# Transformer layer on eight cores: input tiles loaded beside the V weights, four V outputs held open in four banks, and attention filler in quarters

## The chip, the cores and the metric

The kernel runs as one launch on the eight cores of one Trainium2 chip. Each core has its own engines: TensorE (PE, its weight loads shown as PEld), VectorE (DVE), ScalarE (ACT), GpSimd (POOL) and SyncE (SP). The metric is the device time in microseconds of the slowest core; lower is better. There are two kinds of core: the even ones (role 0) own the first 9 blocks of 128 tokens of a sequence, the odd ones (role 1) the last 7. Two cores share one sequence of 2048 tokens.

## The reference

For x of shape (4, 2048, 2048), with 16 heads of 128:

```
h  = layernorm(x)
Q  = (h Wq^T + bq) * 128**-0.25 ;  K = (h Wk^T + bk) * 128**-0.25 ;  V = h Wv^T + bv
x1 = x + softmax(causal(Q K^T)) V Wo^T + bo
g  = layernorm(x1)
y  = x1 + down( silu(gate(g)) * up(g) )        # int weights minus 128, one scale per output row; hidden size 5632
```

## The kernel before

**Work of a core.** An even core normalizes and projects token tiles 0 to 8 (nt=9), an odd core tiles 0 to 15 (nt=16), since its queries attend to every earlier token. Then come attention over 16 heads, the output projection, and the gated feed-forward part with its weights streamed from memory. All matmuls are bf16. Nothing passes between cores.

**The front.** For each tile i of 128 tokens SP loads 1 MB of x into one of four buffers (`load_x`, buffer i % 4). DVE takes the statistics (L592, L593, L597), ACT the standard deviation (`act_std`, L860), DVE the reciprocal (L606) and the normalized bf16 tile (L610). PE transposes it in 16 pieces into banks 4 and 5 (`pe_transpose_tile`, L988), and ACT copies the two banks to the transposed activations (`act_ln_out`, L872). Then PE projects (L1034): an output is 16 matmuls, over 16 chunks of 128 input features, into bank 6 or 7 in turn, and ACT copies it out (`act_proj`: V L886, K L880, Q L883). V has one output of 512 columns for each tile and block of four heads; K has one for each 3 tiles (even cores, 384 columns) or 4 tiles (odd, 512 columns) of one head; Q is similar (384 or 448 columns). `fa[i]` lists the outputs that follow the transposes of tile i, and `pj` numbers all outputs in this order. Before output n starts, PE waits until output n-2, which was in the same bank, has been copied out.

**The start of the front.** SP issues x tiles 0 and 1, and GpSimd the V weights of heads 0 to 3 in four quarters of 1 MB each (read as f32, written as 0.5 MB of bf16). Tiles 2 and 3 are issued by SP only after the third quarter has landed (L412). From tile 4 on a tile also waits for the normalization of the tile that had its buffer (L414). The K weights of head 0 are issued by GpSimd once tile 4 has landed, the Q weights once tile 6 has. PE transposes tiles 0 and 1 and then runs V outputs 0 and 1 side by side, a quarter of the weights at a time. DVE's order is tile 0, 1, 2 (each statistics, then normalization), statistics of 3, statistics of 4, normalization of 3, statistics of 5, normalization of 4, and so on.

**Attention.** A head is cut into slots: 7 on an odd core, one for each query tile. In slot k PE computes the scores (`pe_s`, L1076 and the mask L1078) into banks 0 to 3; DVE takes the maximum (L617), ACT the exponential (L893), DVE scales. PE waits with the scores of the next slot until the exponential is done. In each slot there are two places ("positions") where PE is given filler, ahead of the two parts of the transposes of the slot before (`pe_tr`, L1093, which wait for DVE's copy L645): projections of later heads, and in the last head the output projection's first part (L1051). `fill_b` cuts each filler output into two halves and spreads them evenly over the positions of a head. The attention outputs themselves are at L1110.

**Order.** Every engine runs a list written out in the source; semaphores alone tie them together.

## Time and profile before

| what | value |
| --- | --- |
| median of 3 runs | 1708.64 us (1707.43 to 2020.01) |
| the profiled execution | 1709.04 us |
| its span, slowest core (core 7, odd) | 1707.5 us |
| spans of the odd cores 1, 3, 5, 7 | 1701.6, 1700.8, 1702.9, 1707.5 us |
| spans of the even cores 0, 2, 4, 6 | 1698.0, 1697.9, 1698.8, 1699.3 us |
| core 7: PE busy | 1652.4 us, 97% of the span |
| core 7: DVE, ACT, POOL busy | 994.8, 603.6, 112.7 us |
| core 7: start of the first scores (end of the front) | 129.35 us |
| core 0: start of the first scores | 91.11 us |

The profile is one execution, the same one for all cores. Times in a core's views count from its first instruction. "Idle" in brackets behind an instruction is the time in which its engine stood still before it, with what ended it. Matmuls are pipelined, so a start-to-start distance says more than one matmul's duration.

### The profile page before, as it was taken

To read this page: it belongs to the slowest core of one execution; us is meant where nothing else is said; L and a number is where in the kernel's file an instruction comes from. 1 tells how busy PE (TensorE), PEld (TensorE's weight loads), DVE (VectorE), ACT (ScalarE), POOL (GpSimd) and SP (SyncE) were. 2 spreads that over 40 slices of the span, in tenths; PEclk is the share of its full clock that TensorE was granted. 3 is DMA by queue.
4 is the path that set the end of the run, shared out by engine and by line. 5 is a ranking of instruction groups with operands and counts; after the bars stand their busy time and mean duration, and the time that the engine had idled before them with its cause. 6 is when DMAs were issued, how large, how long until landed. Compare 5 with 4: busy or idle time off the path is not lost.

```text
span 1707.5 us, 25940 instructions; the slowest of 8 cores (1697.9 to 1707.5 us)
## 1 busy us (share of the span) xinstructions
PE 1652.4 (97%) x9504; PEld 850.3 (50%) x9504; DVE 994.8 (58%) x1391; ACT 603.6 (35%) x702; POOL 112.7 (7%) x165
## 2 busy tenths in 40 slices
PE   2999999999999999999889999999999999999998
PEld 1554555555555555555444545555555554444444
DVE  4745555555555555556745678888888886133211
ACT  1544343443344433334320435555555553000000
POOL 0000000000000000000042000000011000000000
PEclk8999999999999999999999999999999999999999
DMA  9625111031111401041383665555555565997810
GB/s 230 195 63 98 19 20 26 15 73 26 25 26 26 75 13 26 13 74 26 93 209 77 219 107 99 99 99 99 99 99 99 99 99 87 177 194 173 189 51 32
DMA packets 39347, 152.37 MB, mean 89 GB/s; under 512 B 4912, under 2 KB 4912, under 8 KB 33712
## 3 DMA queue, kind: packets, MB, share of 16 engines
q0 software_dynamic: 22608, 103.29, 35.2%
q1 hardware_dynamic: 16608, 47.33, 8.5%
q8 instruction: 83, 1.36, 0.3%
q14 instruction: 48, 0.39, 0.1%
HBM read 239.21 MB, written 14.68 MB: 149 GB/s over the span
## 4 chain that ended last, share of the span: by engine, by line
PE 92%; DVE 3%; issue 2%; DMA 2%; ACT 1%; DVEq 0%; POOL 0%; ACTq 0%; SPq 0%; POOLq 0%
PE PS L1034 30%; PE PS L1201 26%; PE PS L1243 16%; PE PS L1110 5%; PE PS L1134 4%; PE PS L1076 4%; PE PS L1093 4%; DVE SM L617 2%; PE PS L1166 1%; DMA AR<-wvp 1%; PE PS L988 1%; PE PS L1051 1%; ACT AR L893 1%; DMA AR<-x 0%; PE PS L1078 0%
## 5 line engine op out<-in xcount | busy, mean ns | idle before, releaser
L1034 PE MATMUL PS<-AR 128*128 128x512 bf16 (+1 forms) x2560 | 581.0, 377 | 7.4 <-ACT AR L872 7.4
L1201 PE MATMUL PS<-AR 128*128 128x448 bf16 x2352 | 445.2, 352 | 1.5 <-DVE AR L838 1.2
L1034 PEld LDWEIGHTS PS<-AR 128*128 128x128 bf16 x2560 | 242.9, 99 | 257.5 <-issue 16.1
L1201 PEld LDWEIGHTS PS<-AR 128*128 128x128 bf16 x2352 | 230.0, 98 | 216.7 <-issue 2.3
L893 ACT ACTIVATE AR<-PS,SM 128x2048 bf16<-128x2048 f32 (+6 forms) x112 | 184.5, 1648 | 311.1 <-DVE SM L617 311.1
L1243 PE MATMUL PS<-AR 128*128 128x512 bf16 x1232 | 266.1, 379 | 0.0
L617 DVE TENSOR_REDUCE SM<-PS 128x1 f32<-128x2048 f32 (+6 forms) x112 | 211.7, 1890 | 89.6 <-PE PS L1078 85.8
L645 DVE COPY AR<-PS 128x1024 bf16<-128x1024 bf16 x224 | 132.1, 590 | 161.9 <-PE PS L1093 161.4
L1243 PEld LDWEIGHTS PS<-AR 128*128 128x128 bf16 x1232 | 120.5, 98 | 145.3
L943 ACT ACTIVATE AR<-AR,SM 128x2048 bf16<-128x2048 bf16 x82 | 159.2, 1991 | 0.0
L1093 PEld LDWEIGHTS PS<-IDT,AR 128*128 128x128 bf16 x1456 | 99.7, 98 | 58.3 <-issue 11.0
L1093 PE MATMUL PS<-IDT,AR 128*128 128x128 bf16 x1456 | 118.3, 219 | 7.5 <-DVE AR L645 7.5
L948 ACT ACTIVATE AR<-PS 128x448 f32<-128x448 f32 x84 | 45.7, 544 | 213.2 <-PE PS L1201 212.0
L1076 PE MATMUL PS<-AR 128*128 128x512 bf16 (+3 forms) x400 | 97.0, 360 | 7.0 <-ACT AR L893 5.4
L780 DVE TENSOR_TENSOR PS<-PS,AR 128x512 f32<-128x512 f32 x28 | 19.5, 698 | 142.3 <-PE PS L1243 142.3
L1110 PE MATMUL PS<-AR 128*128 128x512 bf16 (+1 forms) x448 | 84.0, 339 | 0.5 <-issue 0.2
L629 DVE TENSOR_SCALAR AR<-AR,SM 128x2048 bf16<-128x2048 bf16 (+6 forms) x112 | 73.2, 653 | 13.1 <-DVE SM L626 1.4
L1134 PE MATMUL PS<-AR 128*128 128x512 bf16 x350 | 76.4, 379 | 1.1 <-ACT AR L901 1.1
L886 ACT ACTIVATE AR<-PS 128x512 bf16<-128x512 f32 x64 | 38.1, 595 | 81.9 <-PE PS L1034 81.9
L1110 PEld LDWEIGHTS PS<-AR 128*128 128x128 bf16 x448 | 42.4, 98 | 37.1 <-issue 0.9
L626 DVE RECIPROCAL SM<-SM 128x1 f32<-128x1 f32 x112 | 18.0, 160 | 72.5 <-ACT AR L893 72.5
L1134 PEld LDWEIGHTS PS<-AR 128*128 128x128 bf16 x350 | 34.0, 98 | 41.4 <-issue 1.3
(70 smaller groups left out, 1090.9 us busy)
## 6 DMA issues: line engine op xcount, KB each, us to landing
AR<-wgp POOLq DMA_DIRECT2D x44, 512.0 KB, 6.6
AR<-wup POOLq DMA_DIRECT2D x44, 512.0 KB, 6.9
AR<-x SPq DMA_DIRECT2D x16, 1024.0 KB, 6.4
AR<-wdp POOLq DMA_DIRECT2D x8, 1408.0 KB, 33.3
AR<-wvp POOLq DMA_DIRECT2D x16, 512.0 KB, 9.4
AR<-wkp POOLq DMA_DIRECT2D x16, 512.0 KB, 5.1
AR<-wqp POOLq DMA_DIRECT2D x16, 512.0 KB, 5.3
AR<-wop POOLq DMA_DIRECT2D x4, 2048.0 KB, 13.8
```

The lines of the kernel that those rows point to most:

```text
L617: v.reduce_max(neg_max(k, i), psf[:, c0:c0 + r.width(j)], axis=AX.X, negate=True).then_inc(s_mx, 1)
L629: v.tensor_scalar_mul(p, p, row_rcp(k, i)).then_inc(s_sc, 1)
L645: v.tensor_copy(dst, src).then_inc(p_ev, 1)
L893: a.activation(m.pb[k % 2][:, c0:c0 + w], psf[:, c0:c0 + w], AF.Exp, bias=neg_max(k, i), scale=1.0, accum_out=row_sum(k, i)).then_inc(s_ex, 1)
L943: a.activation(w, w, AF.Identity, bias=sm(41)).then_inc(wr_cv[row], 1)
L1034: mm = t.matmul(out, lhs, rhs, start=(c == 0), stop=(c == NCH - 1))
L1076: t.matmul(psf[:, a0:a1], q, m.kb[h % 2][:, a0 - c0:a1 - c0], start=True, stop=a1 < c1)
L1093: mm = t.transpose(bank16(4)[:, col * 128:(col + 1) * 128], m.pb[k % 2][:, c0 + kt * 128:c0 + (kt + 1) * 128], IDT.ap())
L1110: mm = t.matmul(bank(5)[:, q0:gw], m.vt[h // 4 % 2][:, v0:v0 + 128], m.pt[g][:, kt * gw + q0:(kt + 1) * gw], start=(kt == 0), stop=(kt == ...
L1134: mm = t.matmul(bank(o_bank(n)), m.at[:, c0:c0 + 128], m.wo[dm][:, c * 512:(c + 1) * 512], start=(c == c1), stop=(c == NCH - 1))
L1201: mm = t.matmul(ring(j)[:, 0:r.hw], w[:, c * 128:(c + 1) * 128], h[:, c, :], start=(c == 0), stop=(c == 7))
L1243: mm = t.matmul(ring(j), m.a[k][:, tt * 128:(tt + 1) * 128], m.wd[dm % 2][p][:, (k - k0) * 512:(k - k0 + 1) * 512], start=(k == 0), stop=( ...
```

## The change

- SP no longer waits for the third V quarter: tiles 2 and 3 are issued as soon as SP reaches them. GpSimd issues the K weights of head 0 when tile 3 has landed (tile 4 before).
- V outputs 0 to 3 have four banks (6, 7, 0, 1) and are open together. PE's order is: transposes 0, quarter 0 of V0, transposes 1, quarter 1 of V0, quarters 0 and 1 of V1, transposes 2, quarters 0 and 1 of V2, quarter 2 of V0, V1 and V2, transposes 3, quarters 0 to 2 of V3, quarter 3 of V0 to V3. Then from tile 4 on `fa` goes on, with K part 0 at tile 4 and V4 at tile 5.
- ACT runs one square root early, which brings its table in ahead of tile 0, and takes the standard deviations of tiles 1 to 4 after the copies of tiles 0 to 3.
- Role has a new field `cut`: 2 on even cores (as before), 4 on odd ones. On odd cores each filler output of attention is cut into four pieces.

```diff
-            units = [(f, half) for f in fs for half in range(2)]
+            units = [(f, piece) for f in fs for piece in range(self.cut)]
...
-         fa=[[], [("v", 0, 0), ("v", 0, 1)], [], [("v", 0, 2)], [("v", 0, 3)], [("v", 0, 4)],
-             [("v", 0, 5), ("k", 0, 0)], [("v", 0, 6)], [("v", 0, 7), ("k", 0, 1)], [("v", 0, 8)], [("v", 0, 9)],
+         fa=[[], [], [], [("v", 0, 0), ("v", 0, 1), ("v", 0, 2), ("v", 0, 3)], [("k", 0, 0)], [("v", 0, 4)],
+             [("v", 0, 5)], [("v", 0, 6)], [("v", 0, 7), ("k", 0, 1)], [("v", 0, 8)], [("v", 0, 9)],
...
+        def proj_bank(n):
+            return n - 2 if n in (2, 3) else 6 + n % 2
...
             for i in range(2, r.nt):
-                if i == 2:
-                    s.wait_ge(wvl[2], 16)
                 if i >= 4:
                     s.wait_ge(ln_nm, i - 3)
                 load_x(s, m, i)
...
-            g.wait_ge(xl[0], 32)
+            g.wait_ge(xl[3], 16)
             load_wk(g, m, 0)
...
             a.wait_ge(eps_set, 2)
+            a.activation(sm(42), sm(40), AF.Sqrt, bias=sm(40))
             act_std(a, 0)
-            act_std(a, 1)
             for i in range(r.nt):
-                if 1 <= i < r.nt - 1:
+                if 4 <= i < r.nt - 1:
                     act_std(a, i + 1)
                 act_ln_out(a, r, m, i)
-                if i == 6:
+                if i < 4:
+                    act_std(a, i + 1)
+                if i == 4:
                     a.wait_ge(bqk_set, 2)
...
-            if half == 0:
-                if n >= 2:
-                    t.wait_ge(pj_ev, n - 1)
+            if piece == 0:
+                if n >= 4:
+                    t.wait_ge(pj_ev, {4: 1, 5: 2}.get(n, n - 1))
...
             t.wait_ge(c_id, 16)
+
+            def v_quarters(i, qa, qb):
+                pe_proj_chunks(t, r, m, ("v", 0, i), 4 * qa, 4 * qb)
+
             pe_transpose_tile(t, m, 0)
+            t.wait_ge(ln_ev, 2)
+            v_quarters(0, 0, 1)
             pe_transpose_tile(t, m, 1)
-
-            t.wait_ge(ln_ev, 2)
-            pe_proj_chunks(t, r, m, ("v", 0, 0), 0, 4)
+            v_quarters(0, 1, 2)
             t.wait_ge(ln_ev, 4)
-            for q in range(4):
-                if q:
-                    pe_proj_chunks(t, r, m, ("v", 0, 0), 4 * q, 4 * q + 4)
-                pe_proj_chunks(t, r, m, ("v", 0, 1), 4 * q, 4 * q + 4)
-            for i in range(2, r.nt):
+            v_quarters(1, 0, 2)
+            pe_transpose_tile(t, m, 2)
+            t.wait_ge(ln_ev, 6)
+            v_quarters(2, 0, 2)
+            for i in range(3):
+                v_quarters(i, 2, 3)
+            pe_transpose_tile(t, m, 3)
+            t.wait_ge(ln_ev, 8)
+            v_quarters(3, 0, 3)
+            for i in range(4):
+                v_quarters(i, 3, 4)
+            for i in range(4, r.nt):
                 pe_transpose_tile(t, m, i)
                 for f in r.fa[i]:
-                    pe_proj_half(t, r, m, f, 0)
-                    pe_proj_half(t, r, m, f, 1)
+                    for piece in range(r.cut):
+                        pe_proj_piece(t, r, m, f, piece)
```

## Rows read from the trace of the kernel before

**Rows 1.** Spans and granted TensorE clock of each core.

```profile
core 0: 1698.0 us, clock 0.995
...
core 3: 1700.8 us, clock 0.997
...
core 6: 1699.3 us, clock 0.998
core 7: 1707.5 us, clock 0.994
```

**Rows 2.** The page of core 7: the chain by engine.

```profile
PE 92%; DVE 3%; issue 2%; DMA 2%; ACT 1%; DVEq 0%; POOL 0%; ACTq 0%; SPq 0%; POOLq 0%
```

**Rows 3.** Core 7, order of time, 12 to 50 us: start, length, engine, line, operation.

```profile
30.44 1.88 DVE L592 BATCH_NORM_STATS2 BNS<-AR 128x6 f32<-128x512 f32 x3 [5.77 <-DMA AR<-x]
...
34.11 1.35 DVE L610 TENSOR_SCALAR AR<-AR,SM 128x2048 bf16<-128x2048 f32 x1 [0.18 <-DVE SM L606]
...
35.64 9.08 PE L1034 MATMUL PS<-AR 128*128 128x512 bf16 x28 [7.36 <-ACT AR L872]
...
44.55 1.06 PE L988 MATMUL PS<-IDT,AR 128*128 128x128 bf16 x16
...
45.49 1.93 ACT L872 ACTIVATE AR<-PS 128x1024 bf16<-128x1024 bf16 x2
```

**Rows 4.** Cores 7, 3 and 6, chain of waits, 40 to 60 us: tile 5's transposes; one output.

```profile
54.93 3.45 PE PS L1034 x16
58.38 0.89 PE PS L988 x16
...
53.35 0.89 PE PS L988 x16
...
55.90 0.89 PE PS L988 x16
```

**Rows 5.** Core 7: SP's waits, 0 to 60 us, and order of time, 12 to 54 us.

```profile
SPq L412 <- DMA AR<-wvp: 10.8, 1, 10.8
...
22.25 1.58 SPq L407 DMA_DIRECT2D AR<-x  x2
```

**Rows 6.** Core 0, order of time, 0 to 130 us: landings of tiles 1 and 4.

```profile
15.70 1.88 DVE L592 BATCH_NORM_STATS2 BNS<-AR 128x6 f32<-128x512 f32 x3 [2.93 <-DMA AR<-x]
...
35.50 0.53 POOL L468 DMA_DIRECT2D AR<-wkp  x1 [31.66 <-DMA AR<-x]
```

**Rows 7.** Core 0, DMA queues (packets, MB, share): 6:9, 9:12, 15:18, 33:36 and 0:15 us.

```profile
q1 hardware_dynamic: 57, 0.37, 44.2%
...
q1 hardware_dynamic: 54, 0.44, 49.8%
q0 software_dynamic: 50, 0.20, 47.7%
...
q0 software_dynamic: 144, 0.52, 106.9%
...
q1 hardware_dynamic: 137, 1.01, 100.9%
...
q0 software_dynamic: 214, 0.81, 39.3%
```

**Rows 8.** Core 7, PE in order of time: first slots, then heads 12 to 15.

```profile
136.41 1.15 PE L1076 MATMUL PS<-AR 128*128 128x512 bf16 x4 [2.52 <-ACT AR L893]
...
137.46 5.11 PE L1034 MATMUL PS<-AR 128*128 128x512 bf16 x16
...
756.43 0.27 PE L1093 MATMUL PS<-IDT,AR 128*128 128x128 bf16 x2 [0.97 <-DVE AR L645]
```

**Rows 9.** Core 7, chain of waits, then order of time: slot 2 of head 0.

```profile
146.00 3.45 PE PS L1034 x16
...
149.97 0.68 ACT L880 ACTIVATE AR<-PS,BKS 128x512 bf16<-128x512 f32 x1
```

**Rows 10.** Core 0, PE in order of time, 130 to 400 us: wait for a bank.

```profile
138.13 2.76 PE L1034 MATMUL PS<-AR 128*128 128x384 bf16 x16 [1.43 <-ACT AR L880]
```

More of the change, by code:

```diff
@@ L43 @@
     dparts: list
+    cut: int
     def __post_init__(self):
@@ L148, in ends @@
     def ends(self, k, pos):
-        return [f for f, half in self.fb[k][pos] if half]
+        return [f for f, piece in self.fb[k][pos] if piece == self.cut - 1]
 ROLES = [
@@ L156 @@
          vshare=[2, 2, 2, 2, 1, 3, 2, 2, 2, 3, 2, 2, 2, 0, 0],
-         fa=[[], [("v", 0, 0), ("v", 0, 1)], [], [("v", 0, 2)], [("v", 0, 3)], [("v", 0, 4)],
-             [("v", 0, 5), ("k", 0, 0)], [("v", 0, 6), ("k", 0, 1)],
+         fa=[[], [], [], [("v", 0, 0), ("v", 0, 1), ("v", 0, 2), ("v", 0, 3)], [("k", 0, 0)], [("v", 0, 4)],
+             [("v", 0, 5)], [("v", 0, 6), ("k", 0, 1)],
              [("v", 0, 7), ("q", 0, 0), ("q", 0, 1), ("k", 0, 2), ("q", 0, 2), ("v", 0, 8)]],
-         hw=384, dparts=[0, 8, 18, 31, 44]),
+         hw=384, dparts=[0, 8, 18, 31, 44], cut=2),
     Role(first=9, no=7, nt=16, kw=512, qw=448,
@@ L163 @@
          vshare=[4, 3, 3, 3, 3, 4, 4, 4, 4, 4, 4, 4, 4, 0, 0],
-         fa=[[], [("v", 0, 0), ("v", 0, 1)], [], [("v", 0, 2)], [("v", 0, 3)], [("v", 0, 4)],
[1 row of a table removed]
+         fa=[[], [], [], [("v", 0, 0), ("v", 0, 1), ("v", 0, 2), ("v", 0, 3)], [("k", 0, 0)], [("v", 0, 4)],
[1 row of a table added]
              [("v", 0, 10)], [("v", 0, 11), ("k", 0, 2)], [("v", 0, 12)], [("v", 0, 13), ("q", 0, 0)],
              [("v", 0, 14), ("k", 0, 3), ("q", 0, 1), ("v", 0, 15)]],
-         hw=448, dparts=[0, 12, 22, 33, 44]),
+         hw=448, dparts=[0, 12, 22, 33, 44], cut=4),
 ]
@@ L877, in act_proj @@
             a.wait_ge(pj_mm, n + 1)
-            src = bank(6 + n % 2)
+            src = bank(proj_bank(n))
             if kind == "k":
@@ L990, in pe_transpose_tile, with pe_proj_piece @@
                 mm.then_inc(ln_tr, 1)
-        def pe_proj_half(t, r, m, f, half):
+        def pe_proj_piece(t, r, m, f, piece):
             kind, h, part = f
             n = r.pj[f]
-            if half == 0:
-                if n >= 2:
-                    t.wait_ge(pj_ev, n - 1)
+            if piece == 0:
+                if n >= 4:
+                    t.wait_ge(pj_ev, {4: 1, 5: 2}.get(n, n - 1))
                 if kind == "k":
@@ L1010, in pe_proj_half @@
                         t.wait_ge(ln_ev, 2 * (part + 1))
-            pe_proj_chunks(t, r, m, f, 8 * half, 8 * half + 8)
+            pe_proj_chunks(t, r, m, f, NCH * piece // r.cut, NCH * (piece + 1) // r.cut)
         def pe_proj_chunks(t, r, m, f, ca, cb):
@@ L1017, in pe_proj_chunks @@
                 if kind == "k":
-                    out = bank(6 + n % 2)[:, 0:r.kw]
+                    out = bank(proj_bank(n))[:, 0:r.kw]
                     lhs = m.wk[:, c * 128:(c + 1) * 128]
@@ L1022, in pe_proj_chunks @@
                 elif kind == "q":
-                    out = bank(6 + n % 2)[:, 0:r.qw]
+                    out = bank(proj_bank(n))[:, 0:r.qw]
                     lhs = m.wq[:, c * 128:(c + 1) * 128]
@@ L1029, in pe_proj_chunks @@
                         t.wait_ge(wvl[c // 4], 16 * (h + 1))
-                    out = bank(6 + n % 2)
+                    out = bank(proj_bank(n))
                     c0 = c * r.all + part * 128
@@ L1036, in pe_proj_chunks, with pe_o_part_piece @@
                 mm.then_inc(pj_mm, 1)
-        def pe_o_part_half(t, r, m, tt, half):
+        def pe_o_part_piece(t, r, m, tt, piece):
             n = r.npj + tt
-            if half == 0:
+            if piece == 0:
                 if tt == 0:
@@ L1048, in pe_o_part_half @@
                     t.wait_ge(o_ev, tt - 1)
-            for c in range(OH // 2 * half, OH // 2 * (half + 1)):
+            for c in range(OH * piece // r.cut, OH * (piece + 1) // r.cut):
                 c0 = c * r.own + tt * 128
@@ L1052, in pe_o_part_half @@
                               start=(c == 0), stop=(c == OH - 1))
-            if half:
+            if piece == r.cut - 1:
                 mm.then_inc(o_mm, 1)
         def pe_fill(t, r, m, units):
-            for f, half in units:
+            for f, piece in units:
                 if f[0] == "o":
-                    pe_o_part_half(t, r, m, f[2], half)
+                    pe_o_part_piece(t, r, m, f[2], piece)
                 else:
-                    pe_proj_half(t, r, m, f, half)
+                    pe_proj_piece(t, r, m, f, piece)
         def pe_s(t, r, m, k):
@@ L1249, in pe_share @@
             t.wait_ge(c_id, 16)
+            def v_quarters(i, qa, qb):
+                pe_proj_chunks(t, r, m, ("v", 0, i), 4 * qa, 4 * qb)
             pe_transpose_tile(t, m, 0)
+            t.wait_ge(ln_ev, 2)
+            v_quarters(0, 0, 1)
             pe_transpose_tile(t, m, 1)
-            t.wait_ge(ln_ev, 2)
-            pe_proj_chunks(t, r, m, ("v", 0, 0), 0, 4)
+            v_quarters(0, 1, 2)
             t.wait_ge(ln_ev, 4)
-            for q in range(4):
-                if q:
-                    pe_proj_chunks(t, r, m, ("v", 0, 0), 4 * q, 4 * q + 4)
-                pe_proj_chunks(t, r, m, ("v", 0, 1), 4 * q, 4 * q + 4)
-            for i in range(2, r.nt):
+            v_quarters(1, 0, 2)
[10 more added lines that the diff above has]
+            for i in range(4, r.nt):
                 pe_transpose_tile(t, m, i)
                 for f in r.fa[i]:
-                    pe_proj_half(t, r, m, f, 0)
-                    pe_proj_half(t, r, m, f, 1)
+                    for piece in range(r.cut):
+                        pe_proj_piece(t, r, m, f, piece)
             t.wait_ge(c_msk, 16)
```

## The prediction

> **What bounds the kernel now.** I read four views in this order. First the spans of the cores [rows 1]: the odd core 7 ends last at 1707.5 us, the odd cores 1, 3 and 5 at 1701 to 1703, the even ones at 1698 to 1699. The edit of the attention filler reaches odd cores alone, so both kinds must be followed and the later one counts. Second the chain of core 7 [rows 2]: TensorE carries 92% of it. Time is won only where PE stands still or runs at half clock. Third the order of time of the front [rows 3]: PE stands still for 7.36 us before the second part of V0 and V1, because x tile 2 lands only as DVE has waited 5.77 us for it, and then the 28 matmuls take 9.08 us, against 28 x 3.45/16 = 6.0 us at full clock [rows 3, 4]. From tile 5 on PE runs without a gap. Fourth PE's waits in attention: a handful of about 1 us in heads 12 to 15 and one of 2.52 us in the first slot [rows 8].
>
> So a core's front can be compared at one point: V0 to V3 and the transposes of tiles 0 to 3 done, all the rest of PE's work still ahead and gapless. Before, that point is the start of tile 5's transposes less the 0.89 us of tile 4's: 58.38 - 0.9 = 57.5 on core 7, 53.35 - 0.9 = 52.5 on core 3, 55.90 - 0.9 = 55.0 on core 6 [rows 4].
>
> **The change, part by part.**
>
> *Tiles 2 and 3 freed.* The wait removed lasts 10.8 us and ends at 22.2 us, so SP reaches it only at about 11.4 us [rows 5]: that is when tile 2 is issued, not at 2 us. Tile 1 is then still on its way; it lands at 15.7 us [rows 6]. With both queues busy, 3 us move 0.44 MB of x and 0.20 MB of V weights; alone they move 1.01 and 0.52 MB [rows 7]. A tile of 1.05 MB beside the V weights therefore takes 1.05/0.44 x 3 = 7.2 us: tile 2 lands at 22.9, tile 3 at 30.1, tile 4 at 37.3 us. The V weights (2.10 MB written, 0.81 MB of them by 15 us [rows 7]) need 1.29/0.20 x 3 = 19.4 us more and end near 35; the K weights, now issued at tile 3's landing, follow and go on sharing. Tile 4 landed at 35.5 us before [rows 6], so it comes about 2 us later, though tiles 2 and 3 come earlier. Bounds for tile 4: both streams at their rates alone, 15.7 + 3.15/1.01 x 3 + 1.29/0.52 x 3 = 32.5 us; and the poorer shared rate, 0.37 MB in 3 us, 15.7 + 3 x 8.5 = 41.2 us [rows 7]. I take 37.3, from the window in which both queues were full.
>
> *What tile 4 gates.* DVE does tile 4's statistics before it normalizes tile 3. From a landing to the end of a normalization took 34.11 + 1.35 - 30.44 = 5.0 us [rows 3]; without the hop to ACT, which for tile 3 is already done, 4.6, and 0.25 to PE: 4.85 us. Transposes and copies: 45.49 + 1.93 - 44.55 = 2.9 us [rows 3]. Behind them stand 12 matmuls of V3 and 16 of the last quarters, 28 x 0.216 = 6.0 us [rows 4]. The comparison point comes 13.8 us after tile 4's landing, at 51.1 us. Everything ahead of it (the 36 matmuls of V0 to V2's first three quarters, even at half clock with 0.43 us each, and three transposes) is done by about 39 to 40 us, under tile 4. Gain at the point: 6.4 us on core 7, 1.4 on core 3, 3.9 on core 6; with 51.1 for every core.
>
> *After the point.* DVE's normalization of tile 5 waits for ACT's standard deviation, which is now queued behind the copies of V0 to V3. It comes about 3.2 us after V3 ends, under tile 4's transposes and K part 0, 0.9 + 3.45 us on odd cores and about 0.9 + 2.6 on even ones: cover of 0.3 to 1.1 us. I cost it at nothing; without the cover each us is a us of PE. The K weights, issued near 30 us, land by 43 and are wanted at 52: nothing. The bank waits of outputs 4 and 5 are for copies of V0 and V1: nothing. BQ and BK are small loads behind tile 3 on SP, as before. The early square root takes ACT's table load off tile 0's path, but tile 4's landing doesn't move with it: nothing.
>
> *Quarters in attention, odd cores.* In slot 0 the filler grows from 4 quarters to 5, which fills 0.86 of the 2.52 us [rows 8]. The 16 matmuls behind that wait took 5.11 us on core 7 against 3.45 at full clock: with the shorter stand I expect the clock to hold, about 1.5 us (cores 3, 5 and 7; core 1 had no drop). The first position of heads 13, 14 and 15 had no filler and now gets a quarter: three waits for DVE's copy go, 0.97, 0.97 and 1.19 us long (of the three the first stands in [rows 8]). In head 15's slots 1 to 4, where the maximum and the exponential set the pace, filler falls from 14 quarters to 13: minus 0.75. Sum 3.3 us, 4.8 where the clock had dropped.
>
> **The sum.** Core 7: 1707.5 - 6.4 - 4.8 = 1696.3. Core 3: 1700.8 - 1.4 - 4.8 = 1694.6. Core 6: 1699.3 - 3.9 = 1695.4; core 0, where tile 5's transposes began at 54.8 and the point was 53.9, 1698.0 - 2.8 = 1695.2. All cores end within 2 us, near 1696. The profiled execution took 1709.04 us, 1.5 more than its span, and stands 0.4 above the median of 1708.64. Predicted: 1696.3 + 1.5 = 1697.8, said as 1698 us, 0.6% faster. Own range: tile 4 at 32.5 us gives about 1693; at 41.2 core 6 stays at 1699.3 and core 7 at 1700.2, and with no gain in attention core 7 at 1705: 1693 to 1704.
>
> **Rivals.**
>
> 1. *The bytes are one pool, and the front gains nothing* (0.18). The DMA engines were full from 5 us on, and the last tile that matters lands after all the same bytes. If tile 4 lands at 40 us, the point comes at 54; if PE, after its stand before tile 3's transposes, then runs the 28 matmuls as in rows 3 (9.08 us), at 57. Core 6 then loses 2 us and ends at 1701.3, core 7 keeps 0.5 of its front and the 3.3 of attention and ends at 1703.7: 1705, between 1703 and 1707. For it: tile 4 at 35.5 before, 37.3 after. Against it: V's last quarters now need only 28 matmuls behind it. The Trainium skill, DMA: Bandwidth & Descriptors, "Issuing engines are not separate DMA queues", says that transfers of all issuers run on the same 16 engines and interleave; by that rule the change moves no byte sooner in sum, and the trace agrees, with both rates falling when both queues are busy [rows 7].
> 2. *The front gains more* (0.12): tile 4 lands at 33 and the clock stays full: the point at 47, core 6 at 1691.3, core 7 at 1692: about 1692.
> 3. *Slower: PE waits for a bank in attention* (0.08). In the nine heads with four V outputs, K part 2 ends in the first position of slot 2 and Q part 0, which takes the same bank, now begins in the second, with two quarters between. ACT copies K part 2 only after slot 2's exponential: on core 7 the copy ended at 149.97 + 0.68 = 150.65, and PE would arrive at 146.0 + 5 x 0.86 + 0.45 = 150.8 [rows 9]. The margin is 0.1 us. It decides as soon as the chain of maximum and exponential is longer by more than that. Such a wait costs 1.43 us on the even cores [rows 10]; nine of them and the loss of the other attention gains make core 7 1707.5 - 6.4 + 12.9 = 1714: about 1715.
> 4. *The change doesn't do what it says*: tile 2 is free of the V weights only from 11.4 us; that is in the sum already.
>
> **How the numbers follow.** 0.62 for the forecast, 0.18, 0.12 and 0.08 for the rivals. The range 1690 to 1708 takes in the forecast, rivals 1 and 2, and leaves out rival 3 and some tails. About 2% (34 us) is what a measurement of this kernel can tell from no change; no case reaches it: 0.98 within it, 0.01 on each side.
>
> **What would show it.** In the changed kernel: tile 2's load issued at 11 to 12 us; tile 3's at once behind; GpSimd's K weights at 29 to 31 us; DVE's statistics of tile 4 at 37; tile 3's transposes at 41 to 43; tile 4's transposes at about 51 on all cores; PE gapless from there; slot 1's wait at 1.7 us with the clock full; no waits at the first positions of heads 13 to 15; all cores within 3 us. The prediction is wrong if tile 4 lands past 41 us, if PE waits for DVE between tiles 5 and 8, if PE waits for ACT L880 or L883 in attention on odd cores, or if half clock covers the 28 matmuls.

## The result, and the profile after

The changed kernel takes 1700.76 us (median of six executions), the kernel before 1709.0 us beside it. In some executions of every kernel the cores of one die are granted a lower clock and the time is some per cent longer; the ratios and all that follows leave these out, and the two medians are then 1700.5 and 1708.6 us. The ratio is 0.9956, 95% interval 0.9943 to 0.9969: 7.5 us faster, 8.1 by these medians. The forecast was 1698 us and 11 us of gain. Of the two terms of that gain the front came as forecast on core 7 and smaller on the other cores, and attention did not come as forecast on any.

The spans of the cores after the change (us from first to last instruction, mean granted clock of TensorE):

```profile
core 0: 1697.7 us, clock 0.995
core 1: 1698.0 us, clock 0.998
...
core 3: 1698.9 us, clock 0.997
...
core 6: 1697.0 us, clock 0.996
core 7: 1697.7 us, clock 0.998
```

Core 7, alone at the end in the profiled execution before, gained 9.8 us [rows 1], the other odd cores 1.9 to 4.0, the even ones 0.3 to 3.2. All eight now end within 3.3 us of each other, and **this is what the experiments below have to be read by**: whoever speeds up only the even or only the odd cores doesn't move the time.

The front of core 0, an even one, in order of time (start, length, engine, line, operation; in brackets the idle time ahead and what ended it):

```profile
2.00 10.28 SPq L411 DMA_DIRECT2D AR<-x  x3
...
23.54 1.88 DVE L594 BATCH_NORM_STATS2 BNS<-AR 128x6 f32<-128x512 f32 x3 [2.88 <-DMA AR<-x]
...
36.91 1.88 DVE L594 BATCH_NORM_STATS2 BNS<-AR 128x6 f32<-128x512 f32 x3 [4.25 <-DMA AR<-x]
...
39.96 1.35 DVE L612 TENSOR_SCALAR AR<-AR,SM 128x2048 bf16<-128x2048 f32 x1 [0.18 <-DVE SM L608]
...
41.56 1.05 PE L992 MATMUL PS<-IDT,AR 128*128 128x128 bf16 x16 [3.28 <-DVE AR L612]
...
44.35 8.76 PE L1038 MATMUL PS<-AR 128*128 128x512 bf16 x28 [1.73 <-ACT AR L874]
...
52.95 1.06 PE L992 MATMUL PS<-IDT,AR 128*128 128x128 bf16 x16
```

The first row is SP: three issues, for tile 1 at 2.0 us and for tiles 2 and 3 at its end. Tile 2 lands at 23.5, tile 4 at 36.9 us. DVE does tile 4's statistics first, then normalizes tile 3 at 39.96; PE, idle for 3.28 us, transposes it at 41.56, then runs the 28 matmuls that were left of V and reaches tile 4's transposes, the comparison point of the prediction, at 52.95.

Core 7 over the same stretch:

```profile
1.98 16.89 SPq L411 DMA_DIRECT2D AR<-x  x3
...
27.45 1.88 DVE L594 BATCH_NORM_STATS2 BNS<-AR 128x6 f32<-128x512 f32 x3 [4.90 <-DMA AR<-x]
...
35.13 1.81 DVE L594 BATCH_NORM_STATS2 BNS<-AR 128x6 f32<-128x512 f32 x3
...
35.91 6.11 PE L1038 MATMUL PS<-AR 128*128 128x512 bf16 x20 [1.33 <-ACT AR L874]
...
38.31 1.35 DVE L612 TENSOR_SCALAR AR<-AR,SM 128x2048 bf16<-128x2048 f32 x1 [0.39 <-DVE SM L608]
...
41.85 1.06 PE L992 MATMUL PS<-IDT,AR 128*128 128x128 bf16 x16
...
44.64 6.20 PE L1038 MATMUL PS<-AR 128*128 128x512 bf16 x28 [1.73 <-ACT AR L874]
...
50.68 1.06 PE L992 MATMUL PS<-IDT,AR 128*128 128x128 bf16 x16
```

Three things differ from core 0. SP's third issue ends at 18.87 instead of 12.28 us, so tile 2 lands at 27.4, 4 us later. The transposes of tile 3 carry no bracket: they waited for no data, though normalized x was ready at 39.7, because PE was busy with 20 matmuls until 41.85. And the 28 matmuls take 6.20 us, full clock, where core 0 needs 8.76. Before, this point stood at 57.5 us on core 7 by the chain view of [rows 4], and at 57.3 in the order of time used here.

Attention on core 7:

```profile
129.76 0.97 PE L1080 MATMUL PS<-AR 128*128 128x512 bf16 x4 [1.66 <-ACT AR L895]
...
140.55 2.95 PE L1038 MATMUL PS<-AR 128*128 128x512 bf16 x12
...
141.65 0.68 ACT L882 ACTIVATE AR<-PS,BKS 128x512 bf16<-128x512 f32 x1
...
770.35 0.81 PE L1080 MATMUL PS<-AR 128*128 128x512 bf16 x3 [0.74 <-ACT AR L895]
```

Slot 1's wait is 1.66 us, as forecast, where it was 2.52 [rows 8]. But 12 matmuls of Q part 0 take 2.95 us instead of 2.65: one of them starts 0.52 us after the one before it, where 0.22 is usual, because the bank is free only when ACT has copied K part 2 (141.65 + 0.68 = 142.33), and about 0.25 us more pass until PE starts. Late in attention, in head 13, there is a wait for the exponential (0.74) that was not there before.

For what follows the time of a core is cut at two instructions: its **front end** is the start of its first scores (L1080), and its **attention** is the time from there to the first product of the feed-forward (L1205), so that it takes in the output projection too. What comes after is the same in both kernels (715.7 to 715.9 us on odd cores). On the odd cores, in us:

```
            front end, before -> after    attention, before -> after    span
core 1        126.94 -> 123.05               858.99 -> 859.27           -3.6
core 3        124.32 -> 123.86               860.74 -> 859.26           -1.9
core 5        126.17 -> 123.94               860.79 -> 859.28           -4.0
core 7        129.35 -> 122.71               862.41 -> 859.26           -9.8
```

Even cores, front end: 91.11 -> 90.28, 90.91 -> 87.02, 91.62 -> 88.37, 92.18 -> 89.81. Core 7's 9.8 us are 6.6 in the front and 3.2 in attention. But core 1, the one odd core without a clock drop in attention before, has 0.3 us more there than it had. The 1.5 on cores 3 and 5 is one stretch at half clock after slot 0 that is gone, less those 0.3 us; on core 7 a second stretch, at 867 us, is gone as well.

### The profile page after: what moved, and what is told of

Read it like the earlier page. It is cut to its first block, busy times and chain, and to the rows that moved or that the text cites. A ratio compares the mean times of both kernels' runs of the same rounds, so it can differ in the third digit from the quotient of the medians.

```text
span 1698.9 us, 25938 instructions; the slowest of 8 cores (1695.6 to 1698.9 us)
## 1 busy us (share of the span) xinstructions
PE 1649.3 (97%) x9504; PEld 847.1 (50%) x9504; DVE 996.4 (59%) x1391; ACT 603.5 (36%) x703; POOL 114.2 (7%) x165
## 4 chain that ended last, share of the span: by engine, by line
PE 92%; DVE 3%; issue 3%; ACT 1%; DMA 1%; SPq 1%; DVEq 0%; ACTq 0%
PE PS L1038 30%; PE PS L1205 26%; PE PS L1247 16%; PE PS L1114 5%; PE PS L1138 4%; PE PS L1080 4%; PE PS L1097 4%; DVE SM L619 2%; PE PS L1170 1%; PE PS L992 1%; ACT AR L895 1%; DMA AR<-x 1%; SPq L1324 0%; PE PS L1082 0%; PE PS L1055 0%
## 5 line engine op out<-in xcount | busy, mean ns | idle before, releaser
L1205 PE MATMUL PS<-AR 128*128 128x448 bf16 x2352 | 445.2, 352 | 1.5 <-DVE AR L840 1.2
L1205 PEld LDWEIGHTS PS<-AR 128*128 128x128 bf16 x2352 | 230.0, 98 | 216.7 <-issue 2.3
L1097 PEld LDWEIGHTS PS<-IDT,AR 128*128 128x128 bf16 x1456 | 99.1, 98 | 57.5 <-issue 11.1
L1080 PE MATMUL PS<-AR 128*128 128x512 bf16 (+3 forms) x400 | 96.9, 360 | 7.2 <-ACT AR L895 5.7
L1114 PEld LDWEIGHTS PS<-AR 128*128 128x128 bf16 x448 | 42.4, 98 | 37.1 <-issue 0.9
```

The costliest lines, as they stand in the source:

```text
L1080: t.matmul(psf[:, a0:a1], q, m.kb[h % 2][:, a0 - c0:a1 - c0], start=True, stop=a1 < c1)
L1097: mm = t.transpose(bank16(4)[:, col * 128:(col + 1) * 128], m.pb[k % 2][:, c0 + kt * 128:c0 + (kt + 1) * 128], IDT.ap())
L1114: mm = t.matmul(bank(5)[:, q0:gw], m.vt[h // 4 % 2][:, v0:v0 + 128], m.pt[g][:, kt * gw + q0:(kt + 1) * gw], start=(kt == 0), stop=(kt == ...
L1205: mm = t.matmul(ring(j)[:, 0:r.hw], w[:, c * 128:(c + 1) * 128], h[:, c, :], start=(c == 0), stop=(c == 7))
```

## The experiments

Each kernel was timed in five rounds beside the kernel before, on one chip with those sent with it; a line "before" heads each such group. "Time" is a median. "Front end" gives the means of the front ends of the four even and the four odd cores, "last" the longest span of either kind, both from one profiled execution, as is "attention". "Mean span" is the mean of a kind's four spans over all executions; its standard error is 0.1 to 0.5 us.

```
kernel            time    ratio to before [95%]     front end     last         mean span      attention
                                                    even   odd    even   odd    even   odd     odd cores
before          1708.6    1                         91.5  126.7  1699.3 1707.5                 859.0-862.4
changed         1700.5    0.9956 [0.9943, 0.9969]   88.9  123.4  1697.7 1698.9  1696.5 1698.3  859.3
before          1708.1                                                          1699.4 1704.4
undo_quarters   1702.7    0.9971 [0.996, 0.9981]    87.9  123.4  1697.9 1698.6  1696.2 1699.5  858.7-860.4
quarters_alone  1705.4    0.9984 [0.9975, 0.9994]   91.7  128.7  1700.0 1707.3  1698.9 1702.5  859.0-859.3
norm3_first     1701.7    0.9963 [0.995, 0.9976]    84.9  124.1  1693.9 1699.9  1693.0 1699.0  859.0-859.3
v_wait_back     1702.3    0.9966 [0.9953, 0.9979]   90.0  124.7  1699.2 1700.7  1697.9 1699.5  859.0-859.2
before          1709.2                                                          1699.4 1705.1
x_free_alone    1707.9    0.9991 [0.9982, 1.0]      85.9  125.9  1696.3 1706.5  1694.5 1704.3  860.7-862.4
hoist_x2        1702.9    0.9967 [0.9954, 0.998]    90.1  123.7  1699.9 1699.4  1698.2 1699.1  859.0-859.3
evac_first      1700.7    0.9953 [0.9939, 0.9968]   88.6  123.2  1698.7 1695.9  1697.2 1695.7  856.3
combo           1698.3    0.9938 [0.9925, 0.995]    86.6  119.9  1696.7 1694.9  1694.1 1692.4  856.3
before          1709.9                                                          1699.8 1705.6
norm3_evac      1698.8    0.9933 [0.992, 0.9946]    85.8  124.2  1696.7 1697.6  1693.7 1696.1  856.2
norm3_evac_swap 1697.6    0.9929 [0.9916, 0.9942]   86.9  119.9  1695.5 1695.8  1691.7 1695.0  856.2
norm3_evac_wk   1698.9    0.9934 [0.9919, 0.9949]   84.2  124.4  1693.1 1698.2  1692.9 1696.2  856.2-856.3
```

Before and quarters_alone have the same front and differ by 2.0 us in its odd mean: that is the scatter of a front from one execution to the next. Differences of the front ends below 2 us are not read as effects here.

### undo_quarters and quarters_alone: what the quarters in attention do

The changed kernel with `cut=2` for the odd cores (the new front stays):

```diff
-         hw=448, dparts=[0, 12, 22, 33, 44], cut=4),
+         hw=448, dparts=[0, 12, 22, 33, 44], cut=2),
```

> The changed kernel with the attention filler of odd cores cut in halves again; the front stays as changed. Theory A: the quarters gain almost nothing, because in each of the nine heads with four V outputs PE waits 0.3 us for a bank inside the first matmuls of Q part 0 (2.7 us in all), which eats what the quarters save elsewhere. Then from the first scores to the start of head 15 an odd core without a clock drop takes 700.2 us (the kernel before) against 701.2 in the changed one, and the time is 1700 to 1702 us, within 1.5 us of the changed kernel; the gaps of 0.52 us inside the projections vanish. Rival B: the quarters are worth their 3.3 us as predicted, and something in the new front costs it; then this kernel is 3 us slower, near 1704.

And the kernel before with `cut=4` for its odd cores, the old front unchanged:

> The kernel before with the attention filler of odd cores cut in quarters and nothing else. Theory A (each of nine heads pays 0.3 us for a bank wait): from the first scores to head 15 it takes 701.2 us instead of 700.2, less the clock drop of about 1.7 us after slot 0 that three of the four odd cores show in the kernel before; the time is within 2 us of the kernel before, 1707 to 1710. Rival B (quarters gain as predicted): 1704 to 1705. Even cores are unchanged in both.

Measured: with halves attention takes 858.72 to 858.81 us on three odd cores and 860.43 on core 3, which has one drop of the clock at 858 us; with quarters 859.26 to 859.28 in the changed kernel, 858.98 to 859.27 in quarters_alone. **Where the clock holds, the quarters don't gain 3.3 us, they cost 0.5.** Slot 1 of core 7 with halves again:

```profile
130.89 0.97 PE L1080 MATMUL PS<-AR 128*128 128x512 bf16 x4 [2.52 <-ACT AR L895]
```

The wait is back at 2.52 us, and yet slot 1 began 7.06 us after slot 0, as in every one of these kernels. The slot's length is set by the chain scores, maximum, exponential, transposes; the fifth quarter only fills it. What it moves ahead, 0.86 us, is won once in head 0.

The clock is a second effect. In the profiled executions it dropped after slot 0 on three of four odd cores in the kernel before and on three in x_free_alone, which both have halves and the old front, at about 1.7 us each; it dropped there on none in quarters_alone (quarters, old front), on none in undo_quarters (halves, new front), and on none in the kernels with both. **With the old front the quarters did keep the clock, and with the new front it held without them**, though PE stood for the same 2.52 us. Why the front matters is open. The executions taken together say the same: the odd cores of quarters_alone take 1702.5 us on the mean against 1704.4 beside them, at a granted clock of 0.998 against 0.997, and the time is 2.7 us below the kernel before, an interval that leaves out 1. It lies at its rival's 1704 to 1705 us and not at the 1707 to 1710 of theory A; the profiled execution, 1708.9 us, is the slowest of ten. With the new front, the odd cores take 1699.5 us with halves, and 1699.0 in norm3_first on the same chip, which has quarters: no difference that could be told. The time, 1702.7 us, is 0.7 above what was expected.

By heads (core 7, halves to quarters): a head with three V outputs falls from 45.76 to 45.54 us, one with four rises from 48.99 to 49.30. Nine heads have four, heads 0 and 5 to 12, and on core 7 of the changed kernel Q part 0 stands in each of them, for 0.3 us in eight and for 0.6 in one: 3.0 us. PE's waits from 122 to 870 us on core 7, two lines of the kernel before and three of the changed one (us in total, times, longest):

```profile
PE PS L1093 <- DVE AR L645: 7.5, 7, 1.4
PE PS L1076 <- ACT AR L893: 5.4, 6, 2.5
...
PE PS L1080 <- ACT AR L895: 5.7, 7, 1.7
PE PS L1097 <- DVE AR L647: 4.5, 7, 1.0
...
PE PS L1038 <- ACT AR L882: 0.4, 1, 0.4
```

The waits for DVE's copy fall by 3.0 us. Those for the exponential rise by 0.3 although slot 1's is 0.86 shorter, because heads 13 and 14 now have one of 0.74 us each, where head 14 had one of 0.35. Together 2.7 us less, and the stand at the bank, of which this view names only the longest, takes 3.0: 0.3 us more in sum, as measured on core 1.

### evac_first: is it the copy behind the exponential?

ACT copies a finished output ahead of the slot's exponential if its last piece is the slot's first filler:

```diff
+ early = r.fb[k][0][:1] if r.first and k < r.nslot else []
+ first = [f for f, piece in early if piece == r.cut - 1 and f[0] != "o"]
+ for f in first:
+     act_proj(a, r, m, f)
  ...
-         if f[0] != "o":
+         if f[0] != "o" and f not in first:
```

> The changed kernel; on odd cores ACT copies out a projection ahead of a slot's exponential when the output ends with the first filler piece of that slot. Theory A: the gaps of 0.52 us inside the projections (one in each of the heads with four V outputs) are PE's wait for this copy, which stands behind the exponential. They go, and from the first scores to the first product of the feed-forward part an odd core takes 856.5 to 857 us instead of 859.26. Time 1698 to 1699. Rival B: the gaps have another cause (the pieces' boundaries, the weights' landing); they stay, and the time stays at 1700 to 1701.

Core 7, the same place as in the changed kernel (lines stand four further on):

```profile
139.09 0.69 ACT L882 ACTIVATE AR<-PS,BKS 128x512 bf16<-128x512 f32 x1 [2.96 <-PE PS L1042]
...
140.35 1.75 ACT L895 ACTIVATE AR<-PS,SM 128x1792 bf16<-128x1792 f32 x1 [0.58 <-DVE SM L619]
...
141.00 2.65 PE L1042 MATMUL PS<-AR 128*128 128x512 bf16 x12
```

The copy now ends at 139.8, before the exponential at 140.35, which still waits for DVE's maximum; the 12 matmuls take 2.65 us. Attention falls to 856.22 to 856.31 us on all four odd cores, 3.0 below the changed kernel, and not one of the stands is left. That settles the cause of the 0.3 us. Quarters and early copies together are worth 858.8 - 856.3 = 2.5 us against the halves of undo_quarters: 0.86 in head 0, 0.2 in each of heads 1 to 4, 0.7 from head 15 on, and nothing in heads 13 and 14. The forecast's 3.3 is near that only in sum: it had counted 1.9 on heads 13 and 14 and nothing on heads 1 to 4. Halves with early copies were not run.

**The time did not move**, where 1698 to 1699 us were expected: 0.9953 against 0.9956. The odd cores end at 1694.3 to 1695.9, but even core 6 ends at 1698.7, with code that this edit doesn't reach.

### norm3_first: is DVE's order a gate on even cores, and PE on odd ones?

```diff
- if i < 3:
-     dve_norm(v, m, i, m.xt[i])
+ dve_norm(v, m, i, m.xt[i])
...
+ dve_x_stats(v, m, 4)
- for i in range(3, r.nt):
+ for i in range(4, r.nt):
```

DVE normalizes tile 3 before it waits for tile 4.

> The changed kernel, but DVE normalizes tile 3 right after its statistics, and takes tile 4's statistics after that. Theory A: tile 4's landing (34.7 to 36.9 us) gates the front through this order. Without it tile 3's transposes start near 36 us on even cores and 38 to 39 on odd ones, behind the 20 matmuls of V2 and the third quarters, and tile 4's transposes start 3 to 5 us sooner (45 to 48 us instead of 49.7 to 52.9). The time falls to 1696 to 1698 us. Rival B: the last quarter of the V weights or PE itself is the gate; then tile 4's transposes move by under 1 us and the time stays at 1700 to 1701. Rival C: the front moves, but PE then waits for tiles 5 and 6, whose normalizations come late, and gives it back between tiles 5 and 8.

Core 0, then core 7:

```profile
30.64 1.88 DVE L594 BATCH_NORM_STATS2 BNS<-AR 128x6 f32<-128x512 f32 x3 [1.46 <-DMA AR<-x]
...
36.13 1.88 DVE L594 BATCH_NORM_STATS2 BNS<-AR 128x6 f32<-128x512 f32 x3 [0.47 <-DMA AR<-x]
...
37.81 1.06 PE L992 MATMUL PS<-IDT,AR 128*128 128x128 bf16 x16
...
46.65 1.06 PE L992 MATMUL PS<-IDT,AR 128*128 128x128 bf16 x16
...
36.15 6.44 PE L1038 MATMUL PS<-AR 128*128 128x512 bf16 x20 [1.33 <-ACT AR L874]
...
36.63 1.35 DVE L612 TENSOR_SCALAR AR<-AR,SM 128x2048 bf16<-128x2048 f32 x1 [0.18 <-DVE SM L608]
...
42.42 1.06 PE L992 MATMUL PS<-IDT,AR 128*128 128x128 bf16 x16
```

On the even cores tile 3's transposes come at 35.9 to 37.8 us instead of 39.4 to 41.6, without a stand, and the point at 46.2 to 47.2 instead of 49.7 to 53.0; the front ends fall by 4.0 on the mean. There DVE waiting for tile 4 was the gate, and it cost twice: the stand, and half clock over the matmuls behind it (28 matmuls take 6.20 us on core 4 here, 27 take 8.94 in the changed kernel). A part comes back as a new wait: PE stands 2.3 us for tile 4's normalization on core 4, and 0.5 to 0.8 for tile 5's on three even cores. On odd core 7 x tile 3 is normalized at 36.63 + 1.35 = 38.0 and PE comes for it at 42.4 all the same, behind its 20 matmuls. The time is unchanged and not at the expected 1696 to 1698, since odd cores end last (1699.9 against 1693.9).

### x_free_alone and v_wait_back: the freed tiles, and the order, each alone

x_free_alone is the kernel before without SP's wait for the V weights. v_wait_back is the changed kernel with that wait put back ahead of tile 2.

```diff
+ if i == 2:
+     s.wait_ge(wvl[2], 16)
```

> The kernel before with only SP's wait for the third V quarter taken away; two banks, V0 and V1 side by side, halves in attention, K weights at tile 4's landing as before. Theory A: the freed tiles help with the old order too: tile 2 is there when V0 and V1 end, tile 4 lands 1 to 2 us sooner, and tile 5's transposes start at 50 to 52.5 us on even cores instead of 54.3 to 55.7; time 1704 to 1706 us. Rival B: only together with the four banks does the freeing pay, since the last V quarter now lands near 35 us and V0 and V1 wait for it; tile 5's transposes stay within 1 us and the time within 1.5 us of the kernel before.

> The changed kernel with the wait for the third V quarter put back ahead of tile 2's load; four banks, the new order of the V quarters and the quarters in attention stay. Theory A: the bytes are one pool and tile 4 is the gate, so freeing tiles 2 and 3 brings the front little: tile 2 lands near 28 us instead of 23 to 27, tile 4 within 1 us of the changed kernel's (35 to 38), and tile 4's transposes start within 1.5 us of the changed kernel's. Time 1700 to 1702. Rival B: the free x tiles are what the front gained; then tile 4's transposes start 3 us later and the time is 1703 to 1705.

Core 4, tile 4's statistics, tile 3's transposes and the row at the comparison point (in x_free_alone tile 5's transposes, 0.9 us after the point, as before); then tile 3's transposes and what follows them in the changed kernel; then the first and last of these rows in v_wait_back (there tile 4's transposes):

```profile
34.85 1.88 DVE L590 BATCH_NORM_STATS2 BNS<-AR 128x6 f32<-128x512 f32 x3 [2.52 <-DMA AR<-x]
...
39.50 1.05 PE L986 MATMUL PS<-IDT,AR 128*128 128x128 bf16 x16 [2.06 <-DVE AR L608]
...
48.31 1.06 PE L986 MATMUL PS<-IDT,AR 128*128 128x128 bf16 x16
...
39.47 1.05 PE L992 MATMUL PS<-IDT,AR 128*128 128x128 bf16 x16 [2.42 <-DVE AR L612]
...
42.25 8.94 PE L1038 MATMUL PS<-AR 128*128 128x512 bf16 x27 [1.73 <-ACT AR L874]
...
38.49 1.88 DVE L596 BATCH_NORM_STATS2 BNS<-AR 128x6 f32<-128x512 f32 x3 [0.70 <-DMA AR<-x]
...
54.54 1.06 PE L994 MATMUL PS<-IDT,AR 128*128 128x128 bf16 x16
```

The two kinds of cores answer in opposite ways. **Even**: the old order with freed tiles ends its front at 85.9 us on the mean, 5.5 below before and 2.9 below the changed kernel; over all executions the even cores' spans are 4.8 us below before there and 2.9 in the changed kernel. DVE's list is the same in both, and tile 3's transposes come at the same time behind the same kind of wait, at 39.50 and 39.47 us. But the old order has V2 to run next, and core 4 goes on without a stand at full clock (1.00 granted from 39.5 to 47.4 us) to the point at 47.4; the new order stands 1.73 us more for ACT's copies of tile 3 and then runs at a granted clock of 0.68 to the point at 51.0; that the clock fell because of the second stand is argued, not shown. Theory A was right on the even cores, and its gain too small (tile 5's transposes come at 48.3 to 51.0 us); the time is its rival's, because of the odd ones. **Odd**: the front ends at 125.9, 0.8 below before, inside the scatter, where the changed kernel has 123.4. So on the odd cores, which set the time, the gain of the front is the new order of V; on the even ones it is the freed tiles, and the new order, with DVE's list as it was, gives half of that back. With the wait back, tile 4's statistics begin at 37.2 to 39.0 instead of 34.7 to 36.9 on even cores and the front ends come 1.1 and 1.3 us later: the right sign, but within the scatter. The mean spans say the same, 1.4 and 1.2 us above the changed kernel's, from another chip. The early square root, ACT's new order of the standard deviations, and four banks apart from the new order were not tried alone.

### hoist_x2 and norm3_evac_swap: why SP is late on odd cores

On the odd cores of the changed kernel SP issues tile 2 at 16.6 to 17.8 us, on the even ones at 11.1 to 11.5. Between the issue of tile 1 and it SP reads the core's number and branches; the odd share is the second arm. hoist_x2 issues tile 2 ahead of the branch:

```diff
- for i in range(2, r.nt):
+ for i in range(3, r.nt):
...
  load_x(s, first, 1)
+ load_x(s, first, 2)
  with s.If(s.partition_id() % 2 == 0):
```

> The changed kernel with tile 2's load issued ahead of SP's branch between the two kinds of core, near 2.4 us. On odd cores SP now issues it only at 16.6 to 17.8 us: the branch is done at 11.3 us, but its target's first instruction comes 5 to 6 us later. Theory A (on odd cores tile 2 is the gate, through that late issue): tile 2 lands near 22 to 24 us on all cores instead of 27.5 on odd ones, its transposes start at 28 to 30 instead of 33 us, and tile 4's transposes on odd cores start 1.5 to 3 us sooner (48 to 50). Even cores stay within 1 us. Time 1698 to 1699.5. Rival B: tile 4 gates odd cores as well; tile 2 comes sooner, but tile 4's transposes stay at 50.7 to 51.9 and the time at 1700 to 1701.

Core 7, and then the latest even core, 4:

```profile
25.92 1.87 DVE L594 BATCH_NORM_STATS2 BNS<-AR 128x6 f32<-128x512 f32 x3
...
40.62 1.05 PE L992 MATMUL PS<-IDT,AR 128*128 128x128 bf16 x16 [1.83 <-DVE AR L612]
...
38.83 1.88 DVE L594 BATCH_NORM_STATS2 BNS<-AR 128x6 f32<-128x512 f32 x3 [7.37 <-DMA AR<-x]
...
43.48 1.86 PE L992 MATMUL PS<-IDT,AR 128*128 128x128 bf16 x16 [8.35 <-DVE AR L612]
```

Tile 2 is earlier on the odd cores (its statistics begin at 22.4 to 25.9 us, without a wait for it), and now tile 3's transposes do carry a bracket: DVE's order, hidden until then, is the gate, and the point stays at 51.1 to 52.4. On the even cores tile 2 came 1 us earlier and tile 4 later, 35.7 to 38.8 us. Nothing gained, and the even cores' mean span is 1.6 us above the changed kernel's. Two gates stand behind each other on the odd cores, so both have to go: combo is hoist_x2 with norm3_first and evac_first.

> The changed kernel with three edits: tile 3 normalized ahead of tile 4's statistics, tile 2's load ahead of SP's branch, and the copies of evac_first. Theory A: odd cores, gated by tile 2 through the 20 matmuls behind it, gain from the first two together what even cores gained from the first alone: tile 4's transposes at 46 to 48.5 us on all cores; attention 2.5 us shorter. Odd spans 1692 to 1694, even 1692 to 1694, time 1694 to 1696. Rival B: the odd front stays at 51 us; time 1697 to 1699.

There the odd cores reach the point at 45.4 to 50.8 us and end at 1689.9 to 1694.9, and the even ones end last at 1696.7; the time is 1698.3 us, not 1694 to 1696. On the even cores PE now stands for 1.8 to 4.2 us at the point, for tile 4's normalization; the odd cores' mean span, 1692.4 us, is the lowest here. norm3_evac leaves out the early load:

> The changed kernel with tile 3 normalized ahead of tile 4's statistics and the early copies in attention; tile 2's load stays behind SP's branch. Theory: the two gains fall on different cores. Even cores end as in the run with the normalization alone (1692 to 1694), odd ones 3 us sooner than there (1695.5 to 1697). Time 1697 to 1699, 2 to 3 us under the changed kernel, and no worse than the run of three edits, whose early load of tile 2 cost even cores 2 us. Rival: one of the two spoils the other, or another core's clock decides; 1700 or more.

1698.8 us, odd cores last. norm3_evac_swap keeps the load where it was and exchanges the arms of SP's branch:

```diff
- with s.If(s.partition_id() % 2 == 0):
-     sp_share(s, ROLES[0], first)
+ with s.If(s.partition_id() % 2 == 1):
+     sp_share(s, ROLES[1], last)
```

> The same, with the two arms of SP's branch exchanged in the source: odd cores now fall through, even ones jump. Theory A (the jump costs SP 5 to 6 us, whoever takes it): odd cores issue tile 2 at 11 to 12 us, even ones at 16 to 18; tile 3's transposes on odd cores start 3 to 5 us sooner than with the old order of the arms (38 to 40 instead of 42.4 to 44) and odd cores end at 1691 to 1694; even cores lose 0 to 3 us. Rival B: the lateness belongs to the odd cores for another reason (their DVE and ACT start late too), and the arms' order changes nothing.

SP in norm3_evac on core 7, with its last store; in norm3_evac_swap on core 7, with tile 3's transposes there and the last store, and on core 0:

```profile
1.97 16.74 SPq L411 DMA_DIRECT2D AR<-x  x3
...
1695.09 0.33 SPq L450 DMA_DIRECT2D y<-AR  x1
...
1.98 10.44 SPq L411 DMA_DIRECT2D AR<-x  x3
...
37.36 1.06 PE L996 MATMUL PS<-IDT,AR 128*128 128x128 bf16 x16
...
1689.94 0.33 SPq L450 DMA_DIRECT2D y<-AR  x1
...
1.99 11.43 SPq L411 DMA_DIRECT2D AR<-x  x3
```

The issues of core 7 end at 12.4 instead of 18.7 us, tile 3's transposes come at 35.9 to 40.2 instead of 42.9 to 44.1 on the odd cores, and their front ends fall from 124.2 to 119.9. The even cores, now in the second arm, issue tile 2 at 10.7 to 12.7 us, 0.5 us after the branch, not the 6 us and more that the odd ones took in the same place. That answers to neither theory: a far jump as such isn't the price.

The front's 4.4 us don't all arrive in the span, because the arms differ at the end too. From the last store to the end of its span core 7 takes 1695.1 - 1689.9 = 5.2 us here and 1697.6 - 1695.1 = 2.5 in norm3_evac. In every kernel here the cores whose share is SP's first arm take 5.1 to 5.9 us for this, those of the second arm 2.5 to 3.0; on SP most of the difference lies between the branch that leaves the first arm and its next instruction, 2.6 us on core 7. So the exchange gives the odd cores 4.4 us at the front and takes 2.7 at the end, and spares the even cores 2.7. Over all executions the odd mean span falls by 1.1 us and the even one by 2.0.

The kernel has the **lowest time and ratio of all, 1697.6 us, 0.9929 [0.9916, 0.9942]**: 12 us below the kernel before. Its interval ends just below that of the changed kernel, which begins at 0.9943; it overlaps with those of norm3_evac and combo, so that among these three nothing is decided. Odd and even cores end at 1695.8 and 1695.5.

### norm3_evac_wk: the K weights at tile 4's landing

```diff
- g.wait_ge(xl[3], 16)
+ g.wait_ge(xl[0], 32)
```

> norm3_evac with the K weights of head 0 issued at tile 4's landing again, as in the kernel before. Theory A (the K weights share with tile 4): tile 4 lands 0.5 to 1.5 us sooner, but with tile 3 normalized first it gates nothing, and the K weights, near 44 us, still come before they are wanted at 47: time within 1 us of norm3_evac. Rival B: the K weights come late; PE waits for them by 1 to 3 us behind tile 4's transposes.

Tile 5's statistics come at 38 to 39 us instead of 41 to 43 on even cores, so K weights and x do contend; the time stays at 1698.9 beside norm3_evac's 1698.8. The earlier K weights cost nothing that can be told.

### changed_again

The changed kernel once more, on the chip of the last three:

> The changed kernel itself, for the comparison on this chip with the three beside it: 1700 to 1702 us; from the first scores to the first product of the feed-forward part 859.3 us on odd cores.

Two of its executions count here, and they took 1702.5 and 1702.1 us, where 1700 to 1702 were expected. Its front ends (even 88.3, odd 123.7) and attention (859.22 to 859.32) repeat the first profile.

## Why the prediction was right, and where it missed

**SP reaches tile 2 at 11.4 us** [rows 5]: right on even cores, 11.1 to 11.5. On odd cores it missed by 5 to 6 us. The prediction took the end of the old wait less its length, 22.2 - 10.8, for the time at which SP gets there; what lay between that and the load, the arm of the branch, ran in the wait's shadow and could not be seen.

**Landings.** Tile 2 was put at 22.9 us and came at 22.7 to 23.5 on even cores, 27.4 to 28.3 on odd. Tile 4 was put at 37.3, and its statistics begin, behind a wait for it, at 34.7 to 36.9 on the even cores: somewhat too pessimistic, inside the bounds of 32.5 and 41.2. Its landing barely moved: 34.2 to 38.3 us over the eight cores before, 34.1 to 36.8 after. The Trainium skill, DMA: Bandwidth & Descriptors, "Issuing engines are not separate DMA queues", says that transfers of all issuing engines run on the same 16 DMA engines and interleave. The trace agrees: with both queues busy 3 us moved 0.44 and 0.20 MB, alone 1.01 and 0.52 [rows 7]. Rival 1 read this as no gain. On the even cores the gain lies in tile 2, whose statistics begin 4 to 6.5 us earlier than before, so that PE's work ahead of tile 4 is done while tile 4 is on its way; x_free_alone shows 5.5 us there with nothing else changed.

**The point at 51.1 us on all cores**: 49.7 to 53.0. The place was right, but on each kind of core by luck. On the even cores tile 4 came up to 2.6 us earlier and the chain to tile 3's transposes took 4.65 us where 4.85 were forecast (core 0), and then the 28 matmuls took 7.5 to 8.8 us where 6.0 were forecast, at a granted clock of 0.70 on core 0 where core 7 had 1.00. Ahead of them PE had stood for 2.0 to 5.9 us before the transposes and 1.3 to 1.7 after; in norm3_first, without the first of the two stands, they ran at full clock. The prediction had named half clock over these matmuls as a sign against it, and had priced it at nothing. On the odd cores tile 4 was not the gate at all: late tile 2 keeps PE at its 20 matmuls, partly at half clock, until 42 to 43 us, and the 28 behind them run at full clock. norm3_first shows both at once. The gain on core 7, forecast 6.4, was 6.6; on cores 3, 6 and 0 it was 0.5, 2.4 and 0.8 us at the front end, where 1.4, 3.9 and 2.8 were forecast.

**After the point at no cost**: right. The front ends moved as the points did; on core 7 both by 6.6 (57.3 - 50.7 at the point), and PE has no wait between the point and its first scores.

**Quarters in attention, -3.3 us, -4.8 with the clock**: this step failed. Measured +0.3 where there had been no drop and -1.5 where there had been one. The waits that the forecast named did shrink: 0.86 us in slot 1, 0.97 in each of heads 13 and 14, and 0.65 of the 1.19 in head 15. But in heads 13 and 14 a wait of 0.74 us for the exponential took their place, and these heads are no shorter than with halves. What then cost the rest, and more, is the bank. The margin of 0.1 us of rival 3 left out the way from the copy's end to PE, about 0.25 us, so that rival 3's mechanism was there in nine of nine heads, at 0.3 us in most where it was priced at 1.43 [rows 10], since the copy was late by a hair and not by an exponential: 3.0 us, which evac_first takes away. PE waiting for ACT in attention was the other sign that the prediction had named against itself. The clock's 1.5 us were real with the old front, as quarters_alone shows, but in the changed kernel they can't be credited to the shorter stand: undo_quarters keeps the clock with a stand of 2.52 us.

**The sum.** The spans forecast and found: core 7 1696.3 and 1697.7, core 3 1694.6 and 1698.9, core 6 1695.4 and 1697.0, core 0 1695.2 and 1697.7. On core 7 attention missed by 1.6 us of gain and the front gave 0.2 more than forecast; on core 3 attention missed by 3.3 and the front by 0.9; on the even cores it is nearly all the front. The forecast of the time, 1698 for 1700.8 us, came near because these misses are small beside 1700 us and not because its terms were right. All cores were to end within 2 us, at most 3; it was 3.3.

## What to carry to other kernels

Follow each kind of core on its own: where two kinds end within 2 us, a gain on one of them is invisible in the time, and an edit with no effect may still be half of the best one (norm3_first and evac_first each left the ratio where it was, 0.9963 and 0.9953 beside 0.9956; together they brought it to 0.9933). When a wait is removed, ask what ran in its shadow on the same engine, and when tiles come earlier, look at the order in which the consumer takes them: statistics of the next tile ahead of the normalization of this one cost the even cores' front 4.0 us, more than the 2.6 by which the change had shortened it. Look at more than one execution: the profiled one of quarters_alone was its slowest and hid a gain of 2.7 us. And a bank margin is counted from the end of the copy plus the hop to PE, 0.25 us here, so 0.1 us on paper is a wait.

## What the hardware showed beyond the forecast

- SP issues tile 1 at 2.0 us and the next load at 11.1 at the earliest in the changed kernel. What stands between is only the reading of the core's number (two register loads, 2.5 to 11.1 us) and the branch. Yet the load put ahead of it (hoist_x2) brought tile 2 down only 1 us sooner on even cores, where tile 1 is still on its way until 15 to 16 us.
- The odd cores' arm of SP's branch, second in the program, issued its first load 6.0 to 6.6 us after the branch in the changed kernel; the even cores' arm in the same place 0.5 us after it. Why is open; nothing run here tells whether it is what the arm holds, where its code lies, or what else the DMA engines carry at that moment.
- The cores whose share is the first arm of SP's branch end 5.1 to 5.9 us after the issue of their last store, the others 2.5 to 3.0, and norm3_evac_swap turns that round with the arms. In the kernel before it is the even cores that pay it.
- After slot 0 the clock dropped on three of four odd cores in the two kernels with halves and the old front, and on none in the others, though in undo_quarters PE stood for the same 2.5 us. The drop costs 1.7 us. Its condition is open too.
